# Exponentials at one width of 1024 columns, and the first feed-forward half taken weight tile by weight tile

**Trace summary.** One profiled execution on the slowest core, in us unless ns is written; L12 is line 12 of the kernel. 1 busy time (PEld: TensorE's weight loads), 2 busy tenths in 40 slices (PEclk: granted clock), 3 DMA queues, 4 the chain that ended last, 5 costly groups with the idle time before them and its releaser, 6 DMA issues.

```text
span 2254.0 us, 45271 instructions; the slowest of 8 cores (2239.3 to 2254.0 us)
## 1 busy us (share of the span) xinstructions
PE 2026.7 (90%) x14220; PEld 1019.3 (45%) x14220; DVE 1298.7 (58%) x2483; ACT 1633.5 (72%) x1988; POOL 169.6 (8%) x265
## 2 busy tenths in 40 slices
PE   2799999999967779999999999999999887899998
PEld 1344444444423445545555445545555433344443
DVE  3465655656536656647565476465655623667765
ACT  1454554545538768999999999999999997655452
POOL 2010110101100110000000000000000000111110
PEclk9899999999989989999999999999999999999999
DMA  9796895987844453152242431523314441445441
GB/s 204 197 278 182 231 275 165 261 234 205 229 129 128 124 187 109 57 169 73 90 129 65 128 99 63 159 76 101 122 62 132 108 151 57 141 167 168 137 154 56
DMA packets 122703, 326.85 MB, mean 145 GB/s; under 512 B 10992, under 2 KB 47984, under 8 KB 118896
## 3 DMA queue, kind: packets, MB, share of 16 engines
q1 hardware_dynamic: 84416, 202.32, 30.6%
q0 software_dynamic: 38064, 121.65, 18.7%
HBM read 235.84 MB, written 96.47 MB: 147 GB/s over the span
## 4 chain that ended last, share of the span: by engine, by line
PE 62%; ACT 11%; DVE 10%; issue 9%; DMA 6%; another core or an unknown queue 1%; DVEq 0%; ACTq 0%; SPq 0%; POOLq 0%
PE psS L535 9%; PE psS L633 9%; PE pb L567 9%; ACT Pb L877 9%; PE pb L657 8%; PE pb L654 7%; PE pb L670 6%; PE pb L745 3%; DMA wfb<-WfT 3%; PE psS L726 1%; PE psS L519 1%; PE psS L553 1%; PE pb L681 1%; DMA masks<-mask 1%; PE psS L635 1%
## 5 line engine op out<-in xcount | busy, mean ns | idle before, releaser
L877 ACT ACTIVATE Pb<-psS,bias 128x1024 bf16<-128x1024 f32 (+3 forms) x1280 | 1153.4, 1020 | 85.7 <-PE psS L635 69.7
L633 PE MATMUL psS<-Q_sb,Ksb 64*128 64x512 bf16 (+3 forms) x1280 | 444.0, 347 | 73.1 <-ACT Pb L877 50.0
L635 PE MATMUL psS<-Q_sb,Ksb 64*128 64x512 bf16 (+3 forms) x1280 | 455.0, 356 | 0.0
L654 PE MATMUL pb<-Pb,Vsb 64*128 64x512 bf16 (+3 forms) x1280 | 351.8, 348 | 12.0 <-DVE Pb L1134 6.3
L657 PE MATMUL pb<-Pb,Vsb 64*128 64x512 bf16 (+3 forms) x1280 | 353.3, 346 | 5.1 <-DVE Pb L1134 3.6
L658 PE MATMUL pb<-Pb,Vsb 64*128 64x512 bf16 (+3 forms) x1280 | 356.6, 351 | 0.0
L670 PE MATMUL pb<-xn,wfc 64*128 64x512 bf16 x1024 | 329.2, 379 | 29.6 <-DVE zst L1120 28.6
L655 PE MATMUL pb<-Pb,Vsb 64*128 64x512 bf16 (+3 forms) x1280 | 355.4, 352 | 0.0
L681 PE MATMUL pb<-xn,wfc 64*128 64x512 bf16 x1024 | 329.7, 379 | 0.8 <-DMA xn<-xn_dram 0.8
L1134 DVE TENSOR_TENSOR Pb<-Pb,masks 128x256 bf16<-128x256 bf16 x512 | 146.7, 288 | 291.6 <-ACT Pb L877 289.0
L633 PEld LDWEIGHTS psS<-Q_sb,Ksb 64*128 64x128 bf16 x1280 | 119.3, 93 | 378.0 <-issue 356.3
(11 more groups left out here) (127 smaller groups left out, 2682.7 us busy)
## 6 DMA issues: line engine op xcount, KB each, us to landing
xt<-x_kv SPq DMA_DIRECT2D x64, 512.0 KB, 11.2
z_dram<-zst SPq DMA_DIRECT2D x128, 256.0 KB, 3.0
zb<-z_dram POOLq DMA_DIRECT2D x64, 512.0 KB, 4.8
V_dram<-Vst SPq DMA_DIRECT2D x16, 1536.0 KB, 15.9
Vsb<-V_dram SPq DMA_DIRECT2D x32, 768.0 KB, 6.8
tab<-tabk SPq DMA_DIRECT2D x16, 1024.0 KB, 8.5
gt<-WfT POOLq DMA_DIRECT2D x32, 512.0 KB, 9.6
K_dram<-kr SPq DMA_DIRECT2D x64, 256.0 KB, 6.0
```

The costliest lines, as they stand in the source:

```text
L633: e.matmul(b[:, 128 * a:512], Ksb[0:64, 128 * kc:128 * (kc + 1)], Q_sb[0:64, qc + 128 * a:qc + 512], start=True, stop=True)
L635: e.matmul(b[:, 512 + 128 * a:1024], Ksb[64:128, 128 * kc:128 * (kc + 1)], Q_sb[64:128, qc + 128 * a:qc + 512], start=True, stop=True, til ...
L654: e.matmul(oA, wA[0:64], pA[0:64], start=first, stop=last)
L877: e.activation(out=Pb[G % 5][:].rearrange("p (h t) -> p h t", h=2)[:, :, 128 * a:512], in_=psS[G % 2][:].rearrange("p (h t) -> p h t", h=2 ...
```

**Starting point.**

| what | value |
|---|---|
| median of three runs | 2251.84 us |
| profiled execution, its own time | 2255.64 us |
| profiled execution, span of the slowest core | 2254.0 us |
| granted TensorE clock of the eight cores | 0.969 to 0.978 |
| TensorE (PE) busy | 2026.7 us, 90% |
| ScalarE (ACT) busy | 1633.5 us, 72% |
| VectorE (DVE) busy | 1298.7 us, 58% |
| exponentials (line 877) | 1280 instructions, 1153.4 us busy, 85.7 us idle before them |
| multiplication by the masks (line 1134) | 512 instructions, 288 ns each |
| ternary compares (lines 1058 and 1061) | 753 and 738 ns each |
| sums into `acc0`, `acc1` (lines 1078 and 1082) | 1278 and 1217 ns each |
| load of a weight tile `wfb` from `WfT` | 512 KB, 4.5 us from issue to landing (median) |
| load of a quarter of the tokens `xn` | two of 512 KB, 6.8 us each |

**Task.**

```python
def absmean(W):
    gamma = mean(abs(W)) + 1e-6
    return sign(W / gamma) * minimum(round(abs(W / gamma)), 1.0)

xn = layernorm(x)                                # x: (2, 8192, 1024)
Q, K = rope(xn @ Wq + bq, xn @ Wk + bk)
V = xn @ Wv + bv
attn = softmax(causal(Q @ K.T) / 8)              # 16 heads
s = (attn @ V) @ Wo + bo
h = gelu(xn @ absmean(W_fc).T)                   # 4096 wide
h = layernorm(h) * ln_w + ln_b
g = silu(h @ absmean(W_proj).T)
y = x + s * g
```

**Patch.** A step of a unit now always has 1024 score columns (512 for each head). The first four chunks of the last 16 stay alone; the next four, at 384 columns, each share a step with one of the last four, at 128 columns; the remaining four, at 256 columns, share two steps. A unit has 16s + 10 steps, not 16s + 16, and all units together have 1088 steps, not 1280. A shared step has four score matmuls, eight matmuls with V and one mask multiplication over 512 columns, not 256.

The first feed-forward half goes hidden tile by hidden tile, over all four token blocks. All 2048 tokens stay in SBUF, loaded once; three ternary `W_fc` tiles are kept, not 32. The ternary steps of `W_fc` and `W_proj` are interleaved tile by tile and stand in steps that have neither a mask nor a step of a unit's end. The slots begin at step 64, not 40, and come up to two per step (four in a unit's fourth step), with one step left out after each eight. There are four buffers `zst`, and two each of `rs`, `cx` and `ey`.

```diff
-    xn5 = sbB("xn5", [128, 4096], BF16)
-    zst = [sbB(f"zst{i}", [128, 512]) for i in range(2)]
+    xn5 = sbB("xn5", [128, 4 * 4096], BF16)
+    wfc = [sbB(f"wfc{i}", [128, D], BF16) for i in range(3)]
+    zst = [sbB(f"zst{i}", [128, 512]) for i in range(4)]
     wfb = [sbB(f"wfb{i}", [128, D]) for i in range(2)]
     ta = sbB("ta", [128, D], BF16)
     tb = sbB("tb", [128, D], BF16)
     wpo = [sbB(f"wpo{i}", [128, D], BF16) for i in range(2)]
+    free = sbB("free", [128, D], BF16)
     Ksb = sbB("Ksb", [128, SEQ], BF16)
     Vsb = sbB("Vsb", [128, 64 * 192], BF16)
     Pb = [sbB(f"Pb{i}", [128, 1024], BF16) for i in range(5)]
-    rs = sbB("rs", [128, 512])
-    cx = sbB("cx", [128, 512])
-    ey = sbB("ey", [128, 512])
+    rs = [sbB(f"rs{i}", [128, 512]) for i in range(2)]
+    cx = [sbB(f"cx{i}", [128, 512]) for i in range(2)]
+    ey = [sbB(f"ey{i}", [128, 512]) for i in range(2)]
...
-    NST = [16 * s + 16 for s in range(4)]
+
+
+    NST = [16 * s + 10 for s in range(4)]
     UNITS = [(q, s) for q in range(8) for s in range(4)]
     G0 = [0]
     for q, s in UNITS:
         G0.append(G0[-1] + NST[s])
     NSTEP = G0[-1]
-    STEPS = [(u, q, s, kc, max(0, kc // 4 - 4 * s)) for u, (q, s) in enumerate(UNITS) for kc in range(NST[s])]
-    DIAG = [kc >= 16 * s for (u, q, s, kc, a) in STEPS]
+
+    def parts_of(s):
+        d = 16 * s
+        return ([[(kc, 0, 0)] for kc in range(d + 4)] +
+                [[(d + 4 + i, 1, 0), (d + 12 + i, 3, 384)] for i in range(4)] +
+                [[(d + 8 + i, 2, 0), (d + 9 + i, 2, 256)] for i in (0, 2)])
+
+    STEPS = [(u, q, s, parts) for u, (q, s) in enumerate(UNITS) for parts in parts_of(s)]
+    DIAG = [parts[0][0] >= 16 * s for (u, q, s, parts) in STEPS]
     NDIAG = [0]
     for d in DIAG:
         NDIAG.append(NDIAG[-1] + d)
-
-
-    FREE = [G for G in range(NSTEP) if not DIAG[G]]
-    TILE_STEPS = [(j, i) for j in range(64) for i in range(3 if j < 32 else 6)]
-    PREP = {(FREE[n] if n < 96 else FREE[96 + 3 * (n - 96)]): ji for n, ji in enumerate(TILE_STEPS)}
 
 
 
@@ -270,29 +272,55 @@
 
 
     NB = 4 * HCN
...
-    FILL0 = 40
+    FILL0 = 64
     FILL = [0]
     hold = FILL0
     for G in range(NSTEP):
-        k, a, n = G - G0[STEPS[G][0]], STEPS[G][4], FILL[-1]
-        if G < hold or 4 <= k < 7 or a >= 2:
+        k, n = G - G0[STEPS[G][0]], FILL[-1]
+        if G < hold or k < 2 or 4 <= k < 7 or len(STEPS[G][3]) == 2:
             more = 0
-        elif a == 1 or k >= 7:
-            more = 2 if a == 0 and G % 2 else 1
+        elif k < 4:
+            more = 2 * k - 2
         else:
             more = 2
         more = min(more, 8 - n % 8, 8 * (NB + 1) - n)
         FILL.append(n + more)
         if more and (n + more) % 8 == 0:
-            m = (n + more) // 8
-            hold = G + (7 if m % HCN < 2 and 1 < m < NB else 2)
+            hold = G + 2
     assert FILL[-1] == 8 * (NB + 1)
-    FLOW = [next(G for G in range(NSTEP) if FILL[G + 1] >= 8 * n + 8) for n in range(NB)]
     FDONE = [next(G for G in range(NSTEP) if FILL[G + 1] >= 8 * n + 16) for n in range(NB)]
     BLOCKS_AT = {G: [n for n in range(NB) if FDONE[n] == G] for G in set(FDONE)}
-    RELOAD_AT = {FLOW[HCN * tt - 1]: tt for tt in range(1, 4)}
-
-    FREE_AT = {G0[4 * q + 3] + 16 * r + 15: (q + 1, r) for q in range(7) for r in range(4)}
+
+
+
+
+    NORM = {}
+    at = 0
+    for u in range(31):
+        at = max(at, G0[u + 1] + 2)
+        for i in range(14):
+            NORM[at] = (u, i)
+            at += 1
+    PREP, ORDER = {}, []
+    nf, np_, todo = 0, 0, []
+    for G in range(NSTEP):
+        if DIAG[G] or G in NORM:
+            continue
+        if not todo:
+            if nf < HCN and nf <= np_ + 1 and (nf < 3 or G > FDONE[4 * (nf - 3) + 3] + 1):
+                ORDER.append(nf)
+                nf += 1
+            elif np_ < HCN and np_ < nf:
+                ORDER.append(HCN + np_)
+                np_ += 1
+            else:
+                continue
+            todo = [(len(ORDER) - 1, i) for i in range(3 if ORDER[-1] < HCN else 6)]
+        PREP[G] = todo.pop(0)
+    assert len(ORDER) == 64 and not todo
+    TILE_AT = [ORDER.index(j) for j in range(64)]
+
+    FREE_AT = {G0[4 * q + 3] + min(16 * r + 15, NST[3] - 1): (q + 1, r) for q in range(7) for r in range(4)}
...
-        e.dma_start(out=xn5[0:64, :], in_=xn_dram[0, 0:64, :]).then_inc(q_xl, 16)
-        e.dma_start(out=xn5[64:128, :], in_=xn_dram[0, 64:128, :]).then_inc(q_xh, 16)
+        for tt in range(4):
+            e.dma_start(out=xn5[:, 4096 * tt:4096 * (tt + 1)], in_=xn_dram[tt]).then_inc(q_xt, 16)
...
-            u, q, s, kc, a = STEPS[G]
+            u, q, s, parts = STEPS[G]
             if G >= 2:
                 e.wait_ge(s_ex, G - 1)
-            if kc % 16 == 0 and kc // 16 == s:
+            if parts[0][0] == 16 * s:
                 e.wait_ge(q_kv[s], 32 * (q + 1))
             b = psS[G % 2]
             qc = q * OWN + s * 512
-            e.matmul(b[:, 128 * a:512], Ksb[0:64, 128 * kc:128 * (kc + 1)], Q_sb[0:64, qc + 128 * a:qc + 512],
-                     start=True, stop=True)
-            e.matmul(b[:, 512 + 128 * a:1024], Ksb[64:128, 128 * kc:128 * (kc + 1)],
-                     Q_sb[64:128, qc + 128 * a:qc + 512], start=True, stop=True,
-                     tile_position=(64, 0)).then_inc(s_S, 1)
+            for kc, a, o in parts:
+                w = 512 - 128 * a
+                e.matmul(b[:, o:o + w], Ksb[0:64, 128 * kc:128 * (kc + 1)], Q_sb[0:64, qc + 128 * a:qc + 512],
+                         start=True, stop=True)
+                mm = e.matmul(b[:, 512 + o:512 + o + w], Ksb[64:128, 128 * kc:128 * (kc + 1)],
+                              Q_sb[64:128, qc + 128 * a:qc + 512], start=True, stop=True, tile_position=(64, 0))
+            mm.then_inc(s_S, 1)
 
         def weigh(H, kind, second):
-            u, q, s, kc, a = STEPS[H]
-            first, last = kc == 0 and not second, kc == NST[s] - 1 and second
+            u, q, s, parts = STEPS[H]
             if not second:
                 if DIAG[H]:
                     e.wait_ge(s_mask, NDIAG[H + 1])
                 else:
                     e.wait_ge(s_ex, H + 1)
-                if first and u:
+                if H == G0[u] and u:
                     e.wait_ge(s_ue, u)
             P = Pb[H % 5]
-            wA, wB = Vsb[:, 192 * kc:192 * kc + 128], Vsb[:, 192 * kc + 64:192 * kc + 192]
-            pA, pB = P[:, 128 * a:512], P[:, 512 + 128 * a:1024]
-            oA, oB = cA[:, 128 * a:512], cB[:, 128 * a:512]
-            if kind == 0:
-                e.matmul(oA, wA[0:64], pA[0:64], start=first, stop=last)
-                mm = e.matmul(oB, wB[64:128], pB[64:128], start=first, stop=last, tile_position=(64, 0))
-            else:
-                e.matmul(oB, wB[0:64], pB[0:64], start=first, stop=last)
-                mm = e.matmul(oA, wA[64:128], pA[64:128], start=first, stop=last, tile_position=(64, 0))
+            first = H == G0[u] and not second
+            for n, (kc, a, o) in enumerate(parts):
+                last = H == G0[u + 1] - 1 and second and n == len(parts) - 1
+                w = 512 - 128 * a
+                wA, wB = Vsb[:, 192 * kc:192 * kc + 128], Vsb[:, 192 * kc + 64:192 * kc + 192]
+                pA, pB = P[:, o:o + w], P[:, 512 + o:512 + o + w]
+                oA, oB = cA[:, 128 * a:512], cB[:, 128 * a:512]
+                if kind == 0:
+                    e.matmul(oA, wA[0:64], pA[0:64], start=first, stop=last)
+                    mm = e.matmul(oB, wB[64:128], pB[64:128], start=first, stop=last, tile_position=(64, 0))
+                else:
+                    e.matmul(oB, wB[0:64], pB[0:64], start=first, stop=last)
+                    mm = e.matmul(oA, wA[64:128], pA[64:128], start=first, stop=last, tile_position=(64, 0))
             mm.then_inc(s_pv if second else s_r1, 1)
...
-            tt, hc = divmod(n, HCN)
+            hc, tt = divmod(n, 4)
             if fc == 0:
                 if hc == 0:
-                    e.wait_ge(q_xl, 16 * (tt + 1))
+                    e.wait_ge(q_xt, 16 * 4)
                 if tt == 0:
-                    e.wait_ge(s_tern, hc + 1)
+                    e.wait_ge(s_tern, TILE_AT[hc] + 1)
                 if n >= 2:
                     e.wait_ge(s_zc, n - 1)
-            mm = e.matmul(fps[n % 2][:], wfc[0:64, hc * D + fc * 128:hc * D + (fc + 1) * 128],
-                          xn5[0:64, fc * 512:(fc + 1) * 512], start=(fc == 0), stop=False)
+            mm = e.matmul(fps[n % 2][:], wfc[hc % 3][0:64, fc * 128:(fc + 1) * 128],
+                          xn5[0:64, tt * 4096 + fc * 512:tt * 4096 + (fc + 1) * 512], start=(fc == 0), stop=False)
...
-            e.activation(out=Pb[G % 5][:].rearrange("p (h t) -> p h t", h=2)[:, :, 128 * a:512],
-                         in_=psS[G % 2][:].rearrange("p (h t) -> p h t", h=2)[:, :, 128 * a:512],
-                         func=AF.Exp, scale=0.125, bias=bias8[:, q:q + 1]).then_inc(s_ex, 1)
```

(177 more changed lines are left out.)

**After the run.** New time over old: 0.973, so faster.

The changed kernel takes 2193.17 us (median) against 2252.64 us of the kernel before: 0.973 of its time, 95% interval 0.971 to 0.975. The profiled execution took 2193.31 us, with a span of 2191.8 us on its slowest core. The predicted time was 2187 us, the range 2150 to 2222 us.

What follows compares the result with a forecast made beforehand. The prediction took attention to be bound by ScalarE's exponentials, though not from 700 to 900 us. Its terms, -60 - 35 + 20 + 10 = -65 us, took 2252 to 2187 us, range 2150 to 2222 us.

Steps and rivals of the forecast that it cites:

- -60 us for the widths: Attention's exponentials: 1164.7 us busy in four widths become 1088 full ones at 1.015 us, 1104 us, 60 us less.
- -5 us for the order: Feed-forward and ternary order in attention: 35 us of early waits back, against 20 us for late tiles and 10 us for denser slots.
- ScalarE's exponentials bound attention: Attention: ScalarE's exponentials are the bound, busy 583.84 of 600 us from 1000 to 1600 us, but not before that.
- 35 us back of the early waits for weight tiles: Attention, 700 to 900 us: interleaving ternary tiles spreads weight loads, returning about 35 of 45.8 us idle.
- 20 us against, by masks that come late behind a late tile: Consecutive ternary steps: a late load pushes VectorE behind and its masks hold TensorE, 20 us over 32 tile pairs.
- 10 us against, for two slots in a step: Denser feed-forward slots, two in a step, where TensorE is level with ScalarE: 10 us lost.
- The way to the slower side: VectorE's 4.5 us waits hold exponentials in 32 tile pairs, 144 us against 95, about 2300 us; slower by over 0.5%: 0.05.

**Why the prediction was right.**

The main cause of the measured 59.5 us (2252.64 to 2193.17 us) is the removal of narrow exponentials. With steps of one width alone, and with them the shared masks and the closing of a unit spread over later steps, the kernel took 0.9753 of the time before, about 56 us less; the exponentials' busy time fell from 1153.8 to 1103.3 us and their idle time from 77.9 to 73.9 us (means over the eight cores). With the other part alone, the feed-forward half by weight tile, it took 1.0028 of the time before. The forecast had -60 us for the widths and -5 us for the order, and both sums were near. That the -5 us held is in part luck, as its terms below show.

- **ScalarE's exponentials bound attention: right.** Their busy and idle time together fell by 59.3 us between the two pages, of 62.2 us between the spans of these pages.
- **60 us for 192 fewer, wider exponentials: right in mechanism, a little large.** The forecast added the four widths as separate groups, 1164.7 us, where the page has 1153.4 us for all of them together: neighbours of different widths overlap, and the overlap was counted in both. Against 1.015 us forecast, one of 1088 costs 1103.3 / 1088 = 1.014 us with the width change alone, and 1.022 us in the full change. The term was 50 us of busy time; a further 4 us of that run's gain are idle time.
- **35 us back of the early waits for weight tiles: right in the window that it names, but its reason does not last.** From 700 to 900 us 45.8 us idle became 10.9. The reason was that interleaving spreads the tiles over more of attention. That lowers the rate of loads, not the time between asking for a tile and wanting it. With two buffers a load follows the tile two before it, and where the one between is a `W_fc` tile of three steps, the lead was 2.5 us in the case traced, against landings of 5.0 us (median) and up to 10.2 after the first two tiles. VectorE waited 65.6 us for tiles in all, not 42.7 as before, and from 1000 to 1600 us the idle time of the exponentials rose from 16.2 to 41.6 us.
- **20 us against, by masks that come late behind a late tile: right cause and near in size, wrong path.** The idle time that came between 1000 and 1600 us is 25.4 us. But TensorE waited for masks only 0.6 + 2.1 us in all; it waited 37.7 us for the slots' copies, which stand behind the same compare. A third tile buffer, which changes the lead and neither the work nor its order, took the waits for tiles from 65.6 to 4.4 us, the idle time before the exponentials from 59.9 to 14.9 us, and the kernel to 2141.94 us: late tiles cost the changed kernel some 51 us.
- **10 us against, for two slots in a step: about the size.** The new order makes the busy time of the exponentials 8.6 us longer with wide exponentials (1103.3 to 1111.9) and 7.3 us with narrow ones (1153.8 to 1161.1). That it is the denser slots was not tested by itself; with the third buffer, and so with the waits for tiles nearly gone, 1107.0 us were left, so some of it comes with the waits.
- **Together:** the forecast had -35 + 20 = -15 us of idle time and 10 us of busy time for the order. Beside the wide exponentials it brought -14.0 us idle (73.9 to 59.9) and +8.6 us busy, about -5 us; the two ratios, 0.973 against 0.9753, have intervals that overlap. With the narrow ones it brought -0.1 us idle and +7.3 us busy, about +6 us of the kernel's time. The forecast did not have this dependence on the widths, and no run shows where it comes from; that its sum fits the case built is luck to that extent.
- **The way to the slower side**, VectorE holding the exponentials by 4.5 us in each of 32 tile pairs, was the right thing to fear and was half there: 65.6 us of waits in 24 of 64 tiles, not 144 us in 32 pairs, and ScalarE felt some 45 us of them as idle time. That the two copy buffers in PSUM took up the rest was not tested.

**What to carry to other kernels.**

Give every transfer its lead in time, and compare it with the longest landings seen under the kernel's own traffic, not with the median; here spreading the weight loads over attention without a third buffer left VectorE's waits for them at 65.6 us, against 42.7 us before, and one more buffer took them to 4.4 us. Where a pipeline has items of unequal length, the lead is set by the shortest one in between. Look at what stands behind a waiting instruction in program order: a late weight tile stopped the exponentials here by way of a copy that had nothing to do with it. And when pricing a change by groups of instructions, take the busy time of the whole line, since groups by shape count overlaps twice (1164.7 us in four groups against 1153.4 us for the line).

**What the runs showed of the hardware.**

- **The granted clock falls after a wait.** Windows of the changed kernel around its longest wait for a weight tile, in which ScalarE then stood idle for 7.72 us; columns are the window, length, busy time and instructions of PE, PEld, DVE, ACT and POOL, granted clock, DMA share, GB/s:

```profile
1219.00:1224.00 5.00, 5.00 (x46) 3.74 (x45) 0.36 (x1) 5.00 (x6) 0.53 (x1) 1.00 0.96 323
...
1227.00:1232.00 5.00, 0.05 (x1) 0.08 (x1) 4.58 (x7) 0.00 (x0) 0.00 (x0) 0.70 0.05 21
1232.00:1236.00 4.00, 4.00 (x20) 2.52 (x22) 3.10 (x4) 1.32 (x2) 1.21 (x3) 0.52 0.30 82
1236.00:1240.00 4.00, 3.25 (x30) 1.90 (x26) 1.60 (x3) 3.87 (x4) 0.46 (x1) 1.00 0.78 247
```

  TensorE was idle for 7.09 us. The granted clock was 0.70 while it waited and 0.52 in the 4 us after, close to the lower level of 1.2 GHz, and full again after that. Its matmuls took 0.63 us in place of 0.38, it made 20 in 4 us where 46 fit into 5 before, and ScalarE was busy 1.32 of those 4 us. So a wait costs more than its own length. The Trainium skill ("TensorE: Matmul & The Clock Gate", Part 1) describes the throttled clock as the default state that activity releases; the trace agrees with that.
- **A small load can land late too.** With 64 of 1024 columns loaded, tile loads of 32 KB had a median landing of 2.3 us, and the longest from the third tile on took 6.8 us; full ones of 512 KB took 5.0 and 10.2 us. What held up the late small ones was not taken apart. By the fit in the Trainium skill ("DMA: Bandwidth & Descriptors", Anatomy of one DMA), 2.0 us and the bytes at 436 GB/s, a full tile is estimated at 3.2 us; the quickest in the changed kernel's trace took 3.6 us, and the median is well above, with other transfers under way.
- **Consecutive exponentials overlap.** In the changed kernel one of 1024 columns has a mean of 1.140 us and 1088 of them are busy for 1112.0 us, 1.022 us each.
